# Queries, keys and values of the second layer as three float32r products, with one buffer for the values and an earlier feed-forward

### Which function is being tuned?

```python
xn2 = layernorm(x, ln2_g, ln2_b)                      # x: (8, 512, 256), after the green features
qkv = (xn2 @ w_qkv + b_qkv).reshape(b, n, 3, 8, 64)   # w_qkv: (256, 1536)
q, k, v = qkv[:, :, 0], qkv[:, :, 1], qkv[:, :, 2]
# hebbian_scan, for every batch and head:
#   W_t = exp(-gamma_t * 0.01) * W_{t-1} + 0.1 * outer(k_t, v_t);  out_t = q_t @ W_t
heb = hebbian_scan(q, k, v, gamma)
x = x + heb @ w_out + b_out
xn3 = layernorm(x, ln3_g, ln3_b)
x = x + gelu(xn3 @ w_ff1 + b_ff1) @ w_ff2 + b_ff2     # w_ff1: (256, 1024)
# and the outputs of 8 gated experts, 2 per token, are added to x
```

### What does the change do?

The weights and the transposed normed input of the query, key and value products are each split into a part rounded to float32r and the rest, and each product becomes three float32r products (high by high, low by high, high by low) instead of one float32 product. The raw weights are loaded into `x_all`, which the phase overwrites later, and are split ahead of the first batch. The values have one buffer instead of two, so that three of their four shares move to units 13 to 15 and the fourth (`vl`) to unit 0 of the batch itself. Transposes, feed-forward shares and the addition of the experts stand one or two units earlier than before.

```diff
--- before.py
+++ after.py
@@ -134,7 +134,7 @@
         sem("moe_w_in")
         HW, F1 = T["w_out"].shape[0], T["w_ff1"].shape[1]
 
-        sb("Wqkv", [P, D // P, 3 * HW])
+        G["Wqkv"] = G["x_all"][:, :, :].rearrange("p t d -> p (t d)")[:, 0:D // P * 3 * HW].rearrange("p (c n) -> p c n", c=D // P)
         sb("cols", [P, D // P, 4])
         sb("bqk", [P, 2 * HW // P])
         sb("bf1", [P, F1 // P])
@@ -1111,7 +1111,7 @@
         steps128 = sb("steps128", [P, NT])
         tile_no = sb("tile_no", [P, NS])
 
-        spare = G["Wqkv"][:, :, :].rearrange("p c n -> p (c n)")
+        spare = sb("spare3", [P, 12 * D])
         yT = spare[:, 0:C * N].rearrange("p (c n) -> p c n", n=N)
         stats = sb("stats3", [P, J, 6])
         stats2 = sb("stats32", [P, J, 6])
@@ -1493,7 +1493,7 @@
                 for c in range(C):
                     for k, name in enumerate(("ln2_g", "ln2_b", "ln3_g", "ln3_b")):
                         sp.dma_start(G["cols"][:, c, k:k + 1], column(T[name][c * P:(c + 1) * P])).then_inc(next_in, 16)
-                sp.dma_start(G["Wqkv"][:, :, :], T["w_qkv"].rearrange("(c p) n -> p c n", p=P)).then_inc(next_in, 16)
+                sp.dma_start(G["Wqkv"], T["w_qkv"].rearrange("(c p) n -> p c n", p=P)).then_inc(next_in, 16)
                 for m in range(2 * HW // P):
                     sp.dma_start(G["bqk"][:, m:m + 1], column(T["b_qkv"][m * P:(m + 1) * P])).then_inc(next_in, 16)
                 for f in range(F // P):
@@ -1696,10 +1696,10 @@
         if b == B:
             return (("wo", 0), ("wo", 1), ("t3", 0), ("t3", 1), ("h", 0)) + tuple(
                 s for f in range(1, FT) for s in (("h", f), ("y", f - 1))) + (("y", FT - 1),)
-        full = {0: (("t2", 0), ("wo", 0)), 1: (("t2", 1), ("wo", 1)), 2: (("v", 0), ("qk", 0)), 3: (("v", 1), ("qk", 4)), 4: (("v", 2),),
-                5: (("v", 3), ("t3", 0), ("t3", 1)), 6: (("qk", 1),), 7: (("h", 0), ("qk", 5)), 8: (("h", 1), ("y", 0)),
-                9: (("h", 2), ("y", 1)), 10: (("h", 3), ("y", 2)), 11: (("h", 4), ("y", 3), ("qk", 2)), 12: (("h", 5), ("y", 4), ("qk", 6)),
-                13: (("h", 6), ("y", 5)), 14: (("h", 7), ("y", 6), ("qk", 3)), 15: (("y", 7), ("qk", 7))}[u]
+        full = {0: (("vl", J - 1), ("wo", 0)), 1: (("t2", 0), ("t2", 1), ("wo", 1)), 2: (("qk", 0),), 3: (("qk", 4),), 4: (("t3", 0), ("t3", 1)),
+                5: (("h", 0),), 6: (("h", 1), ("y", 0)), 7: (("h", 2), ("y", 1), ("qk", 1)), 8: (("h", 3), ("y", 2), ("qk", 5)), 9: (("h", 4), ("y", 3)),
+                10: (("h", 5), ("y", 4), ("qk", 2)), 11: (("h", 6), ("y", 5), ("qk", 6)), 12: (("h", 7), ("y", 6)), 13: (("y", 7), ("v", 0)),
+                14: (("v", 1), ("qk", 3)), 15: (("v", 2), ("qk", 7))}[u]
         return tuple(s for s in full if (b + 1 < B if s[0] in ("t2", "qk", "v") else b > 0))
 
     place = {}
@@ -1726,9 +1726,8 @@
         assert NT * D == 4 * HP * N and C * F == HP * N and FT * D == J * HW
         qkT = area[:, 0:2 * HP * N].rearrange("p (m n) -> p m n", n=N)
         hebT = area[:, 3 * HP * N:4 * HP * N].rearrange("p (m n) -> p m n", n=N)
-        v_odd = sb("v_odd", [P, J, HW])
-        vt = (area[:, 2 * HP * N:3 * HP * N].rearrange("p (j n) -> p j n", n=HW), v_odd[:, :, :])
-        Wf2 = v_odd[:, :, :].rearrange("p j n -> p (j n)").rearrange("p (f n) -> p f n", n=D)
+        vt = area[:, 2 * HP * N:3 * HP * N].rearrange("p (j n) -> p j n", n=HW)
+        Wf2 = area[:, 2 * HP * N:3 * HP * N].rearrange("p (f n) -> p f n", n=D)
         Wf1 = area[:, 3 * HP * N:4 * HP * N].rearrange("p (c n) -> p c n", n=F)
         cbc = sb("cbc", [P, N])
         WIDE = sum(N - c * P for c in range(J))
@@ -1739,7 +1738,8 @@
             return wd[:, b % 2, first:first + N - c * P]
 
         xh2, xh3 = sb("xh2", [P, J, D]), sb("xh3", [P, J, D])
-        xT2 = sb("xT2", [P, C, N])
+        xT2h, xT2l = sb("xT2h", [P, C, N], F32R), sb("xT2l", [P, C, N], F32R)
+        Wqh, Wql = sb("Wqh", [P, C, 3 * HW], F32R), sb("Wql", [P, C, 3 * HW], F32R)
         xT3h, xT3l = sb("xT3h", [P, C, N], F32R), sb("xT3l", [P, C, N], F32R)
         xT3 = xh3[:, :, :].rearrange("p j d -> p (j d)").rearrange("p (c n) -> p c n", n=N)
         stats5 = sb("stats5", [P, J, 6])
@@ -1769,8 +1769,15 @@
         bout_added, high_ready, h_ready, y_done, moved = (sem(n) for n in ("bout_added", "high_ready", "h5_ready", "y5_done", "out_ready"))
         res_ready, gathered, moe_added, o_out = (sem(n) for n in ("res_ready", "gathered5", "moe_added", "o_out"))
         v_step, p_step = sem("v5_step"), sem("p5_step")
+        qkv_first, qkv_low, xT2_high, xT2_ready = (sem(n) for n in ("qkv_first", "qkv_low", "xT2_high", "xT2_ready"))
         w_high, w_low, xT3_high, xT3_ready, x_in = (sem(n) for n in ("w_high", "w_low", "xT3_high", "xT3_ready", "x5_in"))
         NW = 3
+
+        PIECES = 3 * C
+        assert 3 * HW == 3 * N
+
+        def piece(i):
+            return i // 3, slice(i % 3 * N, (i % 3 + 1) * N)
 
         def bank(w):
             return WB[:, w % 2, :]
@@ -1881,10 +1888,13 @@
                     w = place[kind, b, n]
                     if kind == "t2":
                         wait_filled(act, w)
+                        if b >= 2:
+                            act.wait_ge(h_ready, (b - 1) * FT)
+                        A(hid[:, n, :], bank(w), ACT.Identity, scale=cols[:, n, 0:1], bias=cols[:, n, 1:2]).then_inc(freed[w % 2], 1)
+                        wait_freed(act, w)
                         if b >= 0:
-                            wait_filled(act, place["qk", b - 1, 2 * HP - 1])
-                            wait_filled(act, place["v", b - 1, J - 1])
-                        A(xT2[:, n, :], bank(w), ACT.Identity, scale=cols[:, n, 0:1], bias=cols[:, n, 1:2]).then_inc(freed[w % 2], 1)
+                            wait_filled(act, place["vl", b, J - 1] if b else place["v", -1, J - 1])
+                        A(xT2h[:, n, :], hid[:, n, :], ACT.Copy).then_inc(xT2_high, 1)
                     elif kind == "qk":
                         wait_filled(act, w)
                         if b >= 0:
@@ -1898,6 +1908,8 @@
                     elif kind == "h":
                         k = (b - 1) * FT + n
                         wait_filled(act, w)
+                        if n < 2:
+                            act.wait_ge(xT2_ready, C * min(b + 2, B))
                         if k >= 2:
                             act.wait_ge(h_ready, k - 1)
                             act.wait_ge(y_done, k - 1)
@@ -1912,13 +1924,21 @@
                         wait_filled(act, place["wo", b, 1])
                     A(hebT[:, hp, :], PO[:, :], ACT.Copy).then_inc(heb_ready, 1)
 
+                def round_first(i):
+                    c, part = piece(i)
+                    A(Wqh[:, c, part], Wqkv[:, c, part], ACT.Copy).then_inc(qkv_first, 1)
+
+                for i in range(PIECES):
+                    round_first(i)
                 act.wait_ge(f_turned, 1)
                 A(fb, S[:, 1, 0:2 * NT], ACT.Copy).then_inc(fb_ready, 1)
                 act.wait_ge(w_in, 16 * NW)
                 A(Wf1h[:, :, :], Wf1, ACT.Copy).then_inc(w_high, 1)
                 A(Wf2h[:, :, :], Wf2, ACT.Copy).then_inc(w_high, 1)
-                decays(0)
                 for kind, n in shares(-1, 0):
+                    if (kind, n) == ("qk", 0):
+                        act.wait_ge(qkv_low, PIECES)
+                        decays(0)
                     share(kind, -1, n)
                 for t in range(LAST + 1):
                     b, u = divmod(t, NU)
@@ -1956,12 +1976,11 @@
                     b, hp = divmod(g, HP)
                     if c == 0 and g:
                         pe.wait_ge(heb_ready, g)
-                    if c == 0 and hp == 0:
-                        wait_freed(pe, place["v", b - 1, J - 2])
-                        wait_freed(pe, place["v", b - 1, J - 1])
+                    if hp == 0:
+                        wait_freed(pe, place["vl", b, c] if b and c == J - 1 else place["v", b - 1, c])
                     pe.wait_ge(p_ready, 2 * t + 2)
                     for e in range(2):
-                        mm = M(PO[e * DH:(e + 1) * DH, c * P:N], vt[b % 2][:, c, (2 * hp + e) * DH:(2 * hp + e + 1) * DH], pm[:, t % 2, e, 0:N - c * P],
+                        mm = M(PO[e * DH:(e + 1) * DH, c * P:N], vt[:, c, (2 * hp + e) * DH:(2 * hp + e + 1) * DH], pm[:, t % 2, e, 0:N - c * P],
                                start=(c == 0), stop=(c == J - 1))
                     mm.then_inc(av_done, 1)
 
@@ -1987,17 +2006,18 @@
                         for j in range(J):
                             mm = nc.tensor.transpose(o[:, j * P:(j + 1) * P], (xh2 if kind == "t2" else xh3)[:, j, n * P:(n + 1) * P], ident[:, :])
                     elif kind == "qk":
-                        if b < 0 and n == 0:
-                            wait_freed(pe, place["t2", b, 0])
-                            wait_freed(pe, place["t2", b, 1])
-                        for c in range(C):
```

(40 more changed lines are left out.)

### What did one profiled run look like?

The page is one execution under the profiler, slowest core; times in us unless marked ns, Lnnn a source line. Parts: engine busy times, 40 slices in busy tenths (PEclk is TensorE's granted clock), DMA queues, the critical chain, the costliest instruction groups (busy, mean ns, idle before and its releaser), DMA issues. The chain is left out here.

```text
span 2395.5 us, 31585 instructions
## 1 busy us (share of the span) xinstructions
PE 2042.8 (85%) x8828; PEld 1122.7 (47%) x8829; DVE 1296.5 (54%) x4060; ACT 775.1 (32%) x1383; POOL 373.2 (16%) x342
## 2 busy tenths in 40 slices
PE   6775799999999999957008999999589999999997
PEld 3452334444444444426004555555334565556556
DVE  3322465565655646546655666666445455545453
ACT  2210155444454444422002333333212233323322
POOL 1023000000000000323373000000212223222220
PEclk8756899999999999975558999999799999999998
DMA  5534423232231322226221111111200110011010
GB/s 183 193 123 162 111 84 122 64 104 90 84 124 62 110 85 67 76 69 239 84 101 33 44 44 44 44 44 44 88 14 10 36 32 26 27 36 33 21 36 27
DMA packets 113238, 180.60 MB, mean 75 GB/s; under 512 B 22249, under 2 KB 71375, under 8 KB 111992
## 3 DMA queue, kind: packets, MB, share of 16 engines
q1 hardware_dynamic: 94200, 129.12, 16.5%
q0 software_dynamic: 14720, 46.06, 5.9%
q10 hardware_dynamic: 4224, 4.19, 0.6%
HBM read 108.08 MB, written 70.80 MB: 75 GB/s over the span
## 5 line engine op out<-in xcount | busy, mean ns | idle before, releaser
L991 DVE TENSOR_REDUCE nm<-MX 128x2 f32<-128x1024 f32 x256 | 312.7, 1221 | 282.6 <-PE MX L873 281.5
L789 ACT ACTIVATE PT<-EX 128x512 f32<-128x512 f32 x512 | 277.7, 597 | 97.1 <-PE EX L861 94.3
L1596 PE MATMUL gp<-gate,xT 128*128 x568 | 259.3, 600 | 0.6 <-ACT xT L1546 0.6
L2084 DVE TENSOR_TENSOR pm<-S,wd 128x512 f32<-128x512 f32 (+3 forms) x256 | 113.5, 485 | 157.1 <-PE S L1951 156.7
L1639 DVE SCALAR_TENSOR_TENSOR z<-z,nrm,dz (+1 forms) x511 | 111.7, 219 | 84.0 <-DVE nrm L1638 83.8
L1596 PEld LDWEIGHTS gp<-gate,xT 128*128 128x128 f32 x568 | 103.9, 193 | 105.1 <-issue 105.1
L1827 POOL DMA_INDIRECT gt<-scratch_ys,slot x64 | 71.0, 1110 | 517.8 <-POOLq L91 427.1
L886 PE MATMUL AV<-PT,V 128*32 128x512 f32 x1024 | 140.1, 621 | 0.6 <-ACT OT L824 0.6
L861 PE MATMUL EX<-Qs,Ks 50*128 50x512 f32 x512 | 131.2, 509 | 9.1 <-ACT PT L789 4.6
L861 PEld LDWEIGHTS EX<-Qs,Ks 50*128 50x128 f32 x512 | 48.8, 187 | 184.2 <-issue 90.8
L1604 PE MATMUL yp<-lin,hidT 128*128 x568 | 134.5, 380 | 0.8 <-ACT hidT L1563 0.8
(11 more groups left out here) (353 smaller groups left out, 3400.7 us busy)
## 6 DMA issues: line engine op xcount, KB each, us to landing
W<-in_W POOLq DMA_DIRECT2D x16, 1024.0 KB, 7.6
scratch_parts<-parts SPq DMA_DIRECT2D x32, 512.0 KB, 3.9
Qs<-scratch_parts SPq DMA_DIRECT2D x192, 64.0 KB, 2.2
Ks<-scratch_parts SPq DMA_DIRECT2D x192, 64.0 KB, 2.2
scratch_xs<-zeros SPq DMA_DIRECT2D x8, 1152.0 KB, 7.5
xt<-scratch_xs SPq DMA_DIRECT2D x71, 128.0 KB, 2.0
scratch_ys<-ysb SPq DMA_DIRECT2D x71, 128.0 KB, 1.7
gate<-in_gate SPq DMA_DIRECT2D x16, 512.0 KB, 12.3
```

The source lines that it names most:

```text
L789: A(PT[:, t % 2, 2 * p + e, :], EX[:, (4 * t + 2 * p + e) % 3, :], ACT.Exp).then_inc(e_done, 1)
L991: v.tensor_reduce(nm[:, g % 2, :, s], MX[:, :, :], AX.X, ALU.max, negate=True).then_inc(max_taken, 1)
L1596: mm = M(gp[:, g, :], xT[:, c, :], gate[:, c, ds(e, 1), g * HID:(g + 1) * HID].squeeze(1), start=(c == 0), stop=(c == C - 1))
L2084: V.tensor_tensor(pm[:, t % 2, e, 0:n], S[:, (2 * t + e) % 3, 0:n], weights(b, c), ALU.mult).then_inc(p_ready, 1)
```

### How fast was the old version?

| | before |
|---|---|
| median of 3 runs | 2397.87 us (2395.33 to 2400.06) |
| profiled execution | 2397.2 us, span 2395.5 us |
| mean granted TensorE clock | 0.905 |
| TensorE matmuls busy | 2042.8 us, 85% of the span |
| VectorE busy | 1296.5 us, 54% |
| ScalarE busy | 775.1 us, 32% |
| GpSimd busy | 373.2 us, 16% |

### What happened to the run time?

Run time went up by 0.97%.

The changed kernel takes 2421.78 us (median of 4 runs, 2421.5 to 2423.43) against 2396.6 us for the kernel before on the same chip: a ratio of 1.0097, with a 95% interval of 1.0073 to 1.0121. It is slower by 1%, about 25 us. The profiled execution has a span of 2419.8 us.

A forecast was written before the change was run, and what follows sets the result against it. TensorE was taken to bound the last phase, busy 77.34 of 79.0 us per batch. Terms summed as 5 - 9 + 1 = -3 us; leaning a little further to faster, it predicted 2393 us, between 2379 and 2405.

The forecast's parts named there:

- Each of 96 shares saves 0.32 us, 31 us in all.: Query, key and value shares, last phase: three float32r products take about 0.32 us less TensorE time each, about 31 us.
- The value product waits for ScalarE's copy of PO about 2 us instead of 0.99, the first Y product about 3.6 us, in all some 5 us more waiting per batch.: TensorE in each batch: 2 us for the copy, 3.6 us behind VectorE and GpSimd, 1 us for smaller waits; some 5 more.
- some of these waits would overlap: TensorE's added waits per batch: partly overlapping, so the forecast leaned a little further to faster than -3 us.
- So a steady batch is one microsecond worse, about +5 us in six batches.: Six batches: some 5 us more waiting against 4 us saved in each, about +5 us in all.
- Set-up and batch 0 save about 4.5 us each.: Set-up before batch 0, and batch 0: no such wait, so each keeps its saving of about 4.5 us.
- The last batch costs 1 us.: Last batch, with two light units at its end: 1 us more.
- The strongest way to slower, 2407 us,: Two waits add fully and batch 0's light units stall on VectorE's products: each batch loses 2 us; slower had chance 0.20.
- That the products or the single value buffer cost the time: Follow-up rival: the products, value buffer or moved value shares cost; 2395 us or more with feed-forward and experts back; no chance given.
- My expectation for the kernel of 2397.4 us: Feed-forward and experts in old units: TensorE waits about 2 us per batch, clock 1.00, period about 76 us, 2366 to 2375 us.

### Why was the prediction wrong?

**The main cause.** The change moved the addition of the experts' outputs two units earlier on VectorE, ahead of the subtraction that gives the low part of the first hidden tile. The addition needs what GpSimd makes just before it, the mask on the decay weights and two additions, and these were not done yet. In one batch of the profile VectorE stood 5.16 us for them, and TensorE stood 3.7 us in front of the first product of the second feed-forward matrix, called Y here (3.3 to 3.7 us in the five batches in the middle of the phase). Then TensorE's granted clock fell to 0.50 (1.2 GHz) for some 5.5 us. With this addition alone put back in its old units the kernel took 2387.4 us instead of 2421.8: 34 us less, and 10 us less than the kernel before. So the one move is worth more than the whole loss of 25 us, and the rest of the change taken together was a gain.

**The balance of a batch.** Over these five batches the period went from 79.84 to 84.46 us, +4.6. The three float32r products saved 78.15 - 74.22 = 3.9 us: these are the busy times in the kernel before and in the kernel with the experts' addition put back, both with the clock at 1.00. The time without TensorE work rose from 1.69 to 6.89, +5.2 us. The same instructions took 77.56 us instead of 74.22, since part of them ran at half clock: +3.3 us. In the two batches where the clock fell only behind the Y wait this was 1.8 and 2.9 us; in the other three, where it fell behind the wait for the copy of PO as well, 3.1 to 4.6 us. The sum, -3.9 + 5.2 + 3.3 = +4.6, is the measured one.

**Point by point.**

- *Each of 96 shares saves 0.32 us, 31 us in all.* Right: 3.9 / 12 = 0.33 us per share. With single float32 products in the new order the kernel took 28.5 us more.
- *The value product waits for ScalarE's copy of PO about 2 us instead of 0.99, the first Y product about 3.6 us, in all some 5 us more waiting per batch.* Right: 1.8 us, 3.7 us and 5.2 us. The forecast then leaned to faster because some of these waits would overlap; that was not borne out, as the waiting came to the full 5 us.
- *So a steady batch is one microsecond worse, about +5 us in six batches.* This step failed. The six batches lost 2.6 + 23.1 = 25.7 us. The missing term is the clock, which the forecast put at nothing: 3.3 us per batch. The prediction priced a wait at its length only, and all products at full clock. Behind the wait, the Y products took 0.41 us instead of 0.28, and the scores of 512 columns 2.04 us a group instead of 1.13. When the same wait was filled with 14 products that nobody reads, the kernel took 2409.0 us instead of 2421.8, with the clock at 1.00 in four batches of five. So part of the loss was not waiting but its after-effect. The Trainium skill, "TensorE: Matmul & The Clock Gate", section "HAM oscillation — how this bites in real kernels", describes this: a wait between groups of matmuls puts the array back to the half rate, and the next group starts slow. The trace agrees, with 0.50 granted for 5.50 us behind a stretch with 0.18 of 3.90 us busy.
- *Set-up and batch 0 save about 4.5 us each.* Right: 8.5 us by the start of batch 1.
- *The last batch costs 1 us.* It cost 4.0 us. TensorE was without work for 5.2 us instead of 3.9, 3.3 us of it at once for the input of the first h product: this is the 1 us that was forecast. Behind that wait the next value product took 1.55 us instead of 0.87, and the slower h, value and score products add up to another 1.3 us: the missing term again. The remaining 1.3 us are output-projection products (7.3 us instead of 6.0 between the two stores that mark the batch); in the kernel before these ran ahead of the first of the two stores.
- *The strongest way to slower, 2407 us,* also had the waits and not the clock, so it too lay below the measured 2421.8 us, as did the upper end of the range, 2405 us.

**What the rivals came to.** That the products or the single value buffer cost the time is refuted: with both kept, the feed-forward and the experts in their old units and the exponentials behind the copy of PO, the kernel took 2368.2 us, 29.5 us below the kernel before. The move of the exponentials is not part of the change; the kernel before waited 1.0 us per batch for that copy, so this move by itself does not account for the 29.5 us. And with one float32 product each again, in the changed kernel's order, the time was 28.5 us longer.

The early feed-forward was a gain in the order in which it was tried. With the experts' addition in its old units, putting the feed-forward back as well made the kernel 10 us slower (2397.4 against 2387.4 us). The value shares had covered ScalarE's exponentials and the copy behind them. Without them TensorE waited 2.9 us for that copy and then ran at half clock for some 5.5 us; the early transposes had filled part of this gap. Making the exponentials behind the copy took away both, and 29 us. The early feed-forward has a price of its own, though: with it TensorE waited up to 1.2 us for the low part of the feed-forward's transposed input and up to 0.8 us for that of a hidden tile, 1.8 us per batch in all, where the kernel of 2368.2 us waited 0.3 us for these two. Whether it would gain or cost with the exponentials behind the copy is not shown; no run has both. My expectation for the kernel of 2397.4 us had missed ScalarE's copy, though the chain was the one that the prediction named for the smaller wait.

What stays open is when the smaller wait for the copy of PO (1.8 us) brings the clock down by itself. In three of the changed kernel's five batches the clock also fell for some 3 to 4 us behind it, besides the fall behind the Y wait; with the experts' addition alone put back, the same wait was there and the clock stayed at 1.00 in all five. The order of the instructions up to it is the same in both kernels. Why the clock fell in some batches and not in others is not shown, and no run took this wait alone away in the changed kernel.

### What carries over to other kernels?

When shares of an engine's work are moved in time, follow each wait that they used to cover: the work that waits on two other engines (here VectorE behind GpSimd behind ScalarE) should keep its old distance, or stand behind what the limiting engine needs next. Price a new wait of the limiting TensorE as its length plus the half-clock stretch that may follow it: here 5.2 us more of waiting in a batch came with 3.3 us of slower work. A saving of TensorE's time shortens the cover too, so look at the order of the engines beside it when a product is made faster: here one line moved on ScalarE gave 29 us.

### What did the runs show of the hardware?

- A wait of 2.9 us, with TensorE busy for 0.77 of 3.50 us, was followed by 5.50 us at a clock of 0.50 in the kernel with the feed-forward put back, while about the same waiting in two pieces, 1.8 and 1.2 us with products between them, left the clock at 1.00 in all five steady batches of the kernel with the experts' addition put back. In the changed kernel the wait of 1.8 us was followed by 0.64 and 0.50 in stretches of 2 us, in three batches of five.
- GpSimd's mask took 4.24 us when VectorE's subtraction of `xT3l` (the low part of the feed-forward's transposed input) ran beside it, and 3.32 us when it did not: since GpSimd's additions stand behind it, up to 0.9 us of the 3.7 us wait may come from that. It is read from timelines, not tried by itself. In the kernel of 2368.2 us the mask stood beside the subtraction again and took 4.25 us; in the kernel before it did not:

```profile
1912.89 3.32 POOL L1839 TENSOR_TENSOR wd<-wd,decay_mask 128x512 f32<-128x512 f32 x4 [10.15 <-ACT wd L1875]
...
1919.96 2.15 DVE L2107 TENSOR_TENSOR xT3l<-xh,xT3h 128x512 fp32r<-128x512 f32 x2
```

- The table load took 1.28 us in each of these batches, and the exponentials began 0.01 us behind it. The Trainium skill, "ScalarE: Activation LUTs", section "What ACT_TABLE_LOAD costs", gives about 1283 ns for the load, which agrees. The same section adds a drain of about 1380 ns to each switch; here the load began 0.02 us behind the last activation, so this trace shows no such drain.
